# A fused cross-attention and mixture-of-experts kernel: early output projections in the last head pair, residual loads ahead of the shared weights, and one LayerNorm pass for x in place of two

### Which function is being tuned?

```python
def attention(ctx, latents, mask, ...):        # latents = _layernorm(x)
    c = layer_norm(ctx, ln_x_w, ln_x_b)
    latents = layer_norm(latents, ln_l_w, ln_l_b)
    q = latents @ Wq
    k, v = split(concatenate([c, latents], axis=1) @ Wkv)
    q = l2norm(q) * q_scale;  k = l2norm(k) * k_scale
    attn = softmax(where(mask, q @ k.T * 8.0, -big))       # 8 heads
    return layer_norm((attn @ v) @ Wo, ln_o_w, ln_o_b)

x = x + attention(ctx_1024, _layernorm(x), mask, ...)
h = _layernorm(x)
shared = silu(h @ shared_w1) * (h @ shared_w2) @ shared_w3          # 256 -> 1024 -> 256
scores = sigmoid(h @ router_w)                                      # 16 experts, the best 2 by scores + bias
routed = sum over the 2 chosen experts: gate * (silu(h @ w1) * (h @ w2) @ w3)   # 256 -> 256 -> 256
x = x + shared + routed
```

### What does the change do?

In stage A, x is normalised once: the scale of the two LayerNorms in a row is computed from the one variance v as 1/sqrt(v (1 + eps) + eps^2), and the buffer between the passes is gone. The context keeps its own single pass. In the last head pair the output of its first chunk is divided straight from the bank, the output projections of tiles 0 and 1 are issued after its two last phases and that of tile 2 after the last weighted values, and VectorE's stage C of tiles 0 and 1 is placed before and after the last tail addition, ahead of the last division. The residual tiles 2 and 3 and a quarter of the shared down weights are loaded before the last division, the rest of those weights after it. GpSimd's bias additions of tiles 0 and 1 move ahead of the last chunk's sums.

```diff
-    def cbanks(t, late=False):
-
-        i = 4 if t == 0 else 2 if t == EARLY and not late else 6
-        return bank[i], bank[i + 1]
+    def y_bank(t):
+
+        if t < EARLY:
+            return ring_bank(ring_at[("sum", NCH - 3 + t)])
+        return bank[2] if t == EARLY else bank[6]
 
+    def turn_bank(t):
+
+        return y_bank(t) if t < EARLY else bank[7]
...
-            wait(sp, x_used, t)
+            wait(sp, xnorm_ready, t)
...
-        for m in range(NCH - 3, NCH - 1):
-            spread_sums(m)
-            repeat_rec(m)
+        spread_sums(NCH - 3)
+        repeat_rec(NCH - 3)
+        w3_rows = sw3[0].rearrange("(u p) d -> p u d", p=P)
+        sp.wait_ge(o_ready, NCH - 1)
+        sp.dma_start(w3s[:, 0:2, :], w3_rows[:, 0:2, :]).then_inc(w3s_loaded, 16)
+        load_res(2)
+        load_res(3)
 
         sp.wait_ge(o_ready, NCH)
-        sp.dma_start(w3s[:, :, :], sw3[0].rearrange("(u p) d -> p u d", p=P)).then_inc(w3s_loaded, 16)
-        for t in range(2, TQ):
+        sp.dma_start(w3s[:, 2:, :], w3_rows[:, 2:, :]).then_inc(w3s_loaded, 16)
+        for t in range(4, TQ):
             load_res(t)
...
-        def deviations(made, count, ready):
+        def deviations(made, count, ready, twice=False):
 
             pool.wait_ge(made, count)
-            g.tensor_tensor(sd[:, :, :], mv[:, :, 1:2], eps[:, :, :], ALU.add)
+            if twice:
+                g.tensor_scalar(sd[:, :, :], mv[:, :, 1:2], 1.0 + LN_EPS, LN_EPS * LN_EPS, ALU.mult, ALU.add)
+            else:
+                g.tensor_tensor(sd[:, :, :], mv[:, :, 1:2], eps[:, :, :], ALU.add)
             g.drain()
             g.tensor_tensor(rs[:, :, :], sd[:, :, :], half[:, :, :], ALU.pow).then_inc(ready, 1)
...
-        deviations(var_ready, 1, rs_ready)
-        deviations(var_ready, 2, rs_ready)
+        deviations(var_ready, 1, rs_ready, True)
...
         def stage_a(t):
-            deviations(var_ready, 2 * t + 3, rs_ready)
-            if not (isinstance(t, int) and t == TQ - 1):
-                deviations(var_ready, 2 * t + 4, rs_ready)
+            deviations(var_ready, t + 2, rs_ready, not (isinstance(t, int) and t == TQ - 1))
...
+        def add_bias(t):
+
+            pool.wait_ge(xres_loaded[t % 2], 32 * (t // 2 + 1))
+            g.tensor_tensor(xres[:, t % 2, :, :], xres[:, t % 2, :, :], lno[:, 1, :].unsqueeze(1).to_broadcast([P, 2, D]),
+                            ALU.add).then_inc(xres_ready, 1)
+
+        def deviations_c(t):
+            for i in range(2):
+                deviations(cvar_ready, 2 * t + i + 1, crs_ready)
+            if t + 2 < TQ:
+                add_bias(t + 2)
 
         for m in range(NCH):
+            if m == NCH - 1:
+                pool.wait_ge(c_loaded, 48)
+                add_bias(0)
+                add_bias(1)
             n = TK * m
             if m >= 2:
                 pool.wait_ge(ring_made, ring_at[("sum", m - 2)] + 1)
@@ -544,11 +568,14 @@
                 pool.wait_ge(summed, ADDS * m + kt - 1)
                 g.tensor_tensor(acc[:, m % 2, :, :], acc[:, m % 2, :, :], prob[:, (n + kt) % PROBS, :, :],
                                 ALU.add).then_inc(summed, 1)
+            if m == NCH - 1:
+                deviations_c(0)
             pool.wait_ge(tail_ready, m + 1)
             pool.wait_ge(summed, ADDS * (m + 1) - 1)
             g.tensor_tensor(acc[:, m % 2, :, :], acc[:, m % 2, :, :], tail[:, :, :], ALU.add).then_inc(summed, 1)
 
 
+        deviations_c(1)
         pool.wait_ge(o_ready, NCH)
         g.memset(upper[:, :], 1.0)
         g.memset(allones[:, :], 1.0)
@@ -563,21 +590,8 @@
         g.drain().then_inc(d_consts, 1)
 
...
+        for t in range(2, TQ):
+            deviations_c(t)
...
             if kt == 0:
-                wait(pe, o_kept, m)
+                if m == NCH - 1:
+                    pe.wait_ge(o_ready, m)
+                else:
+                    wait(pe, o_kept, m)
...
+        def project_o(t):
+            if t == 0:
+                pe.wait_ge(c_loaded, 48)
+                pe.wait_ge(o_ready, NCH - 1)
+                pe.wait_ge(sum_kept, NCH - 2)
+            if t == TQ // 2:
+                pe.wait_ge(o_ready, NCH)
+            if t > EARLY:
+                pe.wait_ge(y_used, t)
+            for c in range(B):
+                for j in range(4):
+                    last = mm_(y_bank(t)[:, c * D:(c + 1) * D], on[:, t, c, j * P:(j + 1) * P], wo_sb[:, j, :],
+                               start=(c == 0 and j == 0), stop=(j == 3), skip_group_check=True)
+            last.then_inc(y_made, 1)
...
@@ -769,33 +801,25 @@
                     total(2 * i)
                 if f == 0 and i:
                     total(2 * i - 1)
+                if not more and f > PHASES:
+                    project_o(f - PHASES - 1)
 
         for i in range(PAIRS):
             stage_b(i)
         for a in range(BATCH):
             weigh(SLOTS * PAIRS - BATCH + a)
+        project_o(EARLY)
         total(NCH - 1)
...
-            if t >= EARLY:
+            if t == EARLY:
+                pe.wait_ge(o_ready, NCH)
+            if t > EARLY:
                 pe.wait_ge(xf_moved, t)
...
+            if g == 0 and u == 0:
+                pe.wait_ge(o_ready, NCH)
+            if g == 0 and u in (0, 2):
+                pe.wait_ge(w3s_loaded, 16 if u == 0 else 32)
             if u == 0:
                 wait(pe, ysh_added, g)
-                pe.wait_ge(w3s_loaded, 16)
...
-                m = 2 * i - 1 if f == 1 else 2 * i if f == PHASES + 1 else -1
+                m = 2 * i - 1 if f == 1 else 2 * i if f == PHASES + 1 and i + 1 < PAIRS else -1
...
         dve.wait_ge(x_loaded, 32)
         variances(xin_, var_ready)
         dve.wait_ge(rs_ready, 1)
-        normalise(xn_, xin_, x_used)
-        v.drain()
-        variances(xn_, var_ready)
-        dve.wait_ge(rs_ready, 2)
-        normalise(xn2_, xn_, xnorm_ready)
+        normalise(xn2_, xin_, xnorm_ready)
...
                 divide_qk(t - 1, 2 * t - 1, 1, True)
-            if not context:
-                dve.wait_ge(rs_ready, 2 * t + 3)
-                normalise(xn_, xin_, x_used)
-                v.drain()
-                variances(xn_, var_ready)
             sum_squares(2 * t, True, 2 * (2 * t))
-            dve.wait_ge(rs_ready, 2 * t + (3 if context else 4))
+            dve.wait_ge(rs_ready, t + 2)
             dve.wait_ge(xt_turned, 2 * t + 2)
-            normalise(xn2_, xin_ if context else xn_, xnorm_ready)
+            normalise(xn2_, xin_, xnorm_ready)
             divide_qk(t, 2 * t, 0, True)
...
-            if m == NCH - 1:
+            if m >= NCH - 2:
                 u = ring_at[("sum", m)]
                 dve.wait_ge(ring_made, u + 1)
                 v.reciprocal(rec[:, m % 2, :], ring_bank(u)[:, :])
@@ -1308,20 +1324,18 @@
...
+                if f == PHASES and not more:
+                    divide(2 * i)
                 for m, first in ((2 * i - 1, 0), (2 * i, PHASES)):
-                    if f == first + 1 and m >= 0:
+                    if f == first + 1 and 0 <= m < NCH - 2:
                         invert_sums(m)
-                    if f == first + 2 and m >= 0:
+                    if f == first + 2 and 0 <= m < NCH - 2:
                         divide(m)
...
         for i in range(PAIRS):
             stage_b(i)
-        add_tail(NCH - 1)
-        divide(NCH - 1)
-
-
         v.drain()
         dve.wait_ge(c_loaded, 48)
...
-            y = lambda c: cbanks(t)[0][:, c * D:(c + 1) * D]
+            y = lambda c: y_bank(t)[:, c * D:(c + 1) * D]
             dve.wait_ge(y_made, t + 1)
...
-        for t in range(FIRST + 1):
-            stage_c(t)
+        stage_c(0)
+        add_tail(NCH - 1)
+        stage_c(1)
+        divide(NCH - 1)
+        v.drain()
+        stage_c(EARLY)
```

More of the change, by code:

```diff
@@ L114, in build @@
     xin = sb("xin", [P, 2, D], stack=first)
-    xn = sb("xn", [P, 2, D], stack=first)
     xn2 = sb("xn2", [P, 2, D], stack=first)
@@ L133, in build @@
     prob = sb("prob", [P, PROBS, 2, QC], stack=early)
-    early.enter_context(nc.sbuf_tensor("rest_of_first", [P, (nc.sbuf_bytes_remaining - first_end) // 4], F32))
+    if nc.sbuf_bytes_remaining > first_end:
+        early.enter_context(nc.sbuf_tensor("rest_of_first", [P, (nc.sbuf_bytes_remaining - first_end) // 4], F32))
     att = ExitStack()
@@ L220, in build @@
     xs_zeroed = sem("xs_zeroed")
-    x_loaded, x_used, var_ready, rs_ready = sem("x_loaded"), sem("x_used"), sem("var_ready"), sem("rs_ready")
+    x_loaded, var_ready, rs_ready = sem("x_loaded"), sem("var_ready"), sem("rs_ready")
     xnorm_ready, xt_turned, xT_ready = sem("xnorm_ready"), sem("xt_turned"), sem("xT_ready")
@@ L529, in _ @@
         g.drain().then_inc(masks_made, 1)
-        with pool.Fori(1, TQ - 1) as t:
+        for t in range(1, TQ):
             stage_a(t)
-        stage_a(TQ - 1)
+        def add_bias(t):
[7 more added lines that the diff above has]
+                add_bias(t + 2)
         for m in range(NCH):
```

(12 more changed lines are left out.)

### What did one profiled run look like?

The page is one execution under the profiler, slowest core; times in us unless marked ns, Lnnn a source line. Parts: engine busy times, 40 slices in busy tenths (PEclk is TensorE's granted clock), DMA queues, the critical chain, the costliest instruction groups (busy, mean ns, idle before and its releaser), DMA issues.

```text
span 917.2 us, 13465 instructions
## 1 busy us (share of the span) xinstructions
PE 826.9 (90%) x4326; PEld 505.1 (55%) x4327; DVE 498.0 (54%) x948; ACT 343.8 (37%) x654; POOL 336.4 (37%) x266
## 2 busy tenths in 40 slices
PE   4999848999999999999999968999849999999986
PEld 2444315554545454545554454766425799999743
DVE  3888675767576766666673255647210333333334
ACT  2444404564545555555645501131000133333200
POOL 3111003655565646565666733310750000000255
PEclk9999957999999999999999988999979999999998
DMA  3002710000000000000002011293520022222243
GB/s 104 24 23 70 240 74 1 1 12 13 13 13 13 13 13 13 13 13 13 13 13 70 13 58 35 83 307 99 195 97 1 18 91 91 89 93 90 80 121 120
DMA packets 55700, 56.24 MB, mean 61 GB/s; under 512 B 12131, under 2 KB 50661, under 8 KB 55653
## 3 DMA queue, kind: packets, MB, share of 16 engines
q1 hardware_dynamic: 51428, 47.23, 16.4%
q0 software_dynamic: 3072, 8.39, 2.9%
q10 hardware_dynamic: 1152, 0.00, 0.1%
HBM read 36.86 MB, written 18.67 MB: 61 GB/s over the span
## 4 chain that ended last, share of the span: by engine, by line
PE 74%; issue 6%; DVE 6%; another core or an unknown queue 4%; ACT 4%; POOL 2%; DMA 2%; DVEq 1%; POOLq 0%; SPq 0%; ACTq 0%
PE bank L732 11%; PE bank L623 10%; PE bank L713 10%; PE bank L904 9%; PE bank L843 8%; PE bank L679 6%; PE bank L913 4%; PE bank L855 4%; PE bank L720 3%; ACT prob L1020 2%; PE bank L788 2%; DVE mx L1229 2%; PE bank L665 2%; PE bank L741 1%
## 5 line engine op out<-in xcount | busy, mean ns | idle before, releaser
L1229 DVE TENSOR_REDUCE mx<-bank 128x1 f32<-128x512 f32 x256 | 164.8, 685 | 66.7 <-PE bank L679 65.8
L1020 ACT ACTIVATE prob<-bank,zero 128x512 f32<-128x512 f32 x256 | 159.9, 689 | 102.3 <-PE bank L720 100.9
L545 POOL TENSOR_TENSOR acc<-acc,prob 128x1024 f32<-128x1024 f32 x64 | 153.4, 2396 | 26.1 <-ACT prob L1020 18.9
L732 PE MATMUL bank<-prob,vn 128*64 128x512 f32 x576 | 134.0, 600 | 0.0
L843 PE MATMUL bank<-xfT,w12s 128*128 128x512 f32 x256 | 118.1, 607 | 0.8 <-ACT xfT L1060 0.8
L597 POOL DMA_INDIRECT slot_result<-slot_results,posi x32 | 30.9, 966 | 197.9 <-DMA slot_results<-yo 183.2
L623 PE MATMUL bank<-wqkv,xT 128*128 128x512 f32 x208 | 92.5, 600 | 2.0 <-ACT xT L946 1.9
L904 PE MATMUL bank<-xsT,w_slot 128*128 128x128 f32 x752 | 91.9, 275 | 1.0 <-ACT xsT L1097 1.0
L904 PEld LDWEIGHTS bank<-xsT,w_slot 128*128 128x128 f32 x752 | 89.2, 191 | 6.0 <-ACT xsT L1097 1.5
L679 PE MATMUL bank<-k_hi,q_hi 64*128 64x512 f32 x256 | 67.3, 511 | 23.7 <-DVE mx L1229 19.6
L855 PE MATMUL bank<-w3s,gsh 128*128 128x256 f32 x256 | 65.9, 402 | 19.2 <-DVE gsh L1332 12.3
(11 more groups left out here) (155 smaller groups left out, 1091.5 us busy)
## 6 DMA issues: line engine op xcount, KB each, us to landing
w12r<-in_L_ffn_routed_w SPq DMA_DIRECT2D x32, 256.0 KB
slot_rows<-zrow SPq DMA_DIRECT2D x47, 128.0 KB, 1.9
xsl<-slot_rows SPq DMA_DIRECT2D x47, 128.0 KB, 2.0
slot_results<-yo SPq DMA_DIRECT2D x47, 128.0 KB, 1.7
w3r<-in_L_ffn_routed_w SPq DMA_DIRECT2D x16, 256.0 KB
rec<-row_sum_reciprocals SPq DMA_DIRECT2D x30, 128.0 KB, 2.8
xin<-in_x SPq DMA_DIRECT2D x16, 128.0 KB, 2.1
w12s<-in_L_ffn_shared_w SPq DMA_DIRECT2D x2, 1024.0 KB, 7.2
```

The costliest lines, as they stand in the source:

```text
L545: g.tensor_tensor(acc[:, m % 2, :, :], acc[:, m % 2, :, :], prob[:, (n + kt) % PROBS, :, :], ALU.add).then_inc(summed, 1)
L732: last = mm_(bank[O_BANK][rows, :], vn[:, kt, b, (2 * j + h) * DH:(2 * j + h + 1) * DH], prob[:, n % PROBS, h, :], start=(kt == 0), stop=( ...
L1020: a(prob[:, n % PROBS, h, :], bank[2 * (n % 2) + h][:, :], ACT.Exp, bias=bias).then_inc(probs_ready, 1)
L1229: v.tensor_reduce(mx[:, h, t, c:c + 1], ring_bank(u)[:, :], AX.X, ALU.max).then_inc(ring_used, 1)
```

### What were the times without the change?

| what | before |
|---|---|
| time, median of 3 runs | 919.87 us (919.58 to 921.45) |
| the profiled execution, its own time | 919.35 us |
| its span in the profile | 917.2 us |
| mean granted TensorE clock | 0.959 of full speed |
| TensorE matmuls busy | 826.9 us (90%) |
| VectorE busy | 498.0 us (54%) |
| ScalarE busy | 343.8 us (37%) |
| GpSimd busy | 336.4 us (37%) |

### What was expected?

The prediction took two stretches as bound by waits, the start and the end of attention. Their savings, 3 + 12 = 15 us, gave 905 us, with a range of 899 to 911.5 us.

### What happened to the run time?

The kernel now needs 1.8% less time.

The changed kernel takes 902.45 us (median of 9 runs, 901.23 to 908.59) and the kernel before 919.85 us in the same comparison (10 runs, 913.98 to 923.55): a ratio of 0.9816, 95% interval [0.9791, 0.9841]. Timed once more beside other kernels, where the kernel before took 924.18 us, the changed kernel took 903.95 us, a ratio of 0.9793 [0.9766, 0.982].

What follows compares the result with a forecast made beforehand.

Steps and rivals of the forecast that it cites:

- 3 us saved at the start: Start of stage A: the second LayerNorm pass, ending 3.05 us after the first, goes while TensorE waits; saving 3 us.
- 12 us at the end of attention: End of attention: projections and stage C of tiles 0 and 1 go earlier, so the first shared unit starts 12 us earlier.
- TensorE is nearly full, so the early projections delay the last sum by 12 us: Last attention phases: two projections and a wait delay scores and values 5 to 8 us, the third the sum 3.6 more.
- The wait for the chunk that is now divided directly: Last phases of attention: TensorE waits about 1 us for that chunk, counted within the 5 to 8 us delay.
- The first shared unit starts near 543 us, 12 us earlier: Behind attention: stage C of tiles 0 and 1 is already finished after the last sum at about 541 us.
- the later tiles of that stage gain nothing: Stage A: later tiles hide under projections that keep TensorE busy, so dropping the second pass pays nothing there.
- Everything behind shifts along: After attention: shared units keep TensorE busy, and the scatter starts earlier by as much as was gained.
- The feared second stop of VectorE and ScalarE: Ahead of the scatter: another stop like the 16.24 us one idles TensorE 16 us more, about 921 us; slower 0.03.
- The earlier residual loads: End of attention, around the shared units: the residual loads stop ending waits there; no separate size given.

### Why was the prediction right?

The forecast was 905 us, as 3 us saved at the start and 12 us at the end of attention. Measured were 902.45 us against 919.85 us. The medians lie 17.4 us apart, the two profiled executions 16.3 us. In their profiles the gain is 15.27 us by the fifth output projection, as 1.53 us at the start and 13.74 us at the end of attention. So the mechanism at the end of attention was right, and the sum came out as near as it did partly by luck: one term was 1.5 us too large and the other 1.7 us too small.

**The main cause.** The gain is made between the sum over partitions of the last head pair's first chunk ("the first sum") and the output projection of tile 4 (the fifth), a stretch that shrinks from 62.01 to 48.27 us, so by 13.74 us. Before, TensorE waited for the last division, projected three tiles, and waited again until VectorE had taken two of them through LayerNorm, residual sum and LayerNorm; the first shared unit started 26.12 us behind the start of the last reciprocal. Now it starts 1.81 us behind it. Both halves of the overlap are needed: with the projections and VectorE's passes moved back behind the last division, and all else of the change kept, the kernel came to 0.9954 of the time before, which is what the single LayerNorm pass gives alone (0.9961); with only VectorE's passes moved back it came to 1.002. The whole change with the two LayerNorm passes kept came to 0.9858, 13.1 us less than the kernel before, and its stretch was the same 48.27 us.

**"TensorE is nearly full, so the early projections delay the last sum by 12 us" was right.** The last sum starts 10.07 us later (537.80 against 527.73 us), and 11.60 us later counted from the first sum. Three projections of 3.72 us are 11.16 us of it. The wait for the chunk that is now divided directly had been put at 1 us and took 0.57 us. That chunk's product took 0.69 us although GpSimd was adding exponentials at the same time (from 511.46 to 521.33 us). Before, the product of the same chunk took 2.46 us beside GpSimd's additions, with its input copied to SBUF by ScalarE, and that of the chunk before it 1.24 us, also beside them:

```profile
499.81 1.24 DVE L1280 TENSOR_TENSOR on<-o_raw,rec 128x512 f32<-128x512 f32 x1 [4.80 <-DMA rec<-row_sum_reciprocals]
...
520.25 2.46 DVE L1280 TENSOR_TENSOR on<-o_raw,rec 128x512 f32<-128x512 f32 x1 [4.94 <-DMA rec<-row_sum_reciprocals]
```

The other 13 products of this form in the kernel before took 0.68 us each, and at all of them GpSimd was idle. The Trainium skill, SBUF — State Buffer, section "SBUF: two separate sides", says that VectorE and GpSimd exclude each other on a shared pair of ports for whole instructions, and that a VectorE instruction with two SBUF inputs takes part in this against a GpSimd operation that reads SBUF. The trace agrees: beside GpSimd's additions 1.24 and 2.46 us with two SBUF inputs, 0.69 us with one input in a bank.

**"The first shared unit starts near 543 us, 12 us earlier" was right.** It starts at 540.73 us, 14.24 us earlier; 1.53 us of that come from the start of the kernel, which the forecast counted apart, so 12.71 us are its own. The two VectorE passes that this takes out of the wait, put at about 7 us each, took 7.2 and 6.2 us before. What the sum left out is the clock in the shared units. It had priced the projections at full clock (3.6 us each in place of 13.5 us for three, of which a lower clock made 2.6 us: 48 matmuls at 0.280 us, where at full clock one takes 0.226 us). But the first two shared units also ran partly at the lower clock before, 9.25 us against 7.37 us now (3.67 + 3.70 us). These 1.9 us, less a new wait of 0.84 us between the two, bring the 12.71 us to the 13.74 us of the stretch. With the gaps closed the granted clock is 1.00 throughout the stretch.

**"3 us at the start" was the mis-sized term.** The forecast took the 3.05 us by which the second pass follows the first, and called them the time between their ends; these are 3.68 us apart (6.89 and 10.57 us), as the second pass took 1.36 us and the first 0.73 us. The 3 us hold all the same, since the single pass takes 1.37 us: the normalised tile is there 3.08 us earlier. Two things then took from it. TensorE's projections wait also for the small LayerNorm vectors, which land at 10.52 us, and ScalarE sat idle for 0.86 us until then. And the projections begin at the lower clock, which rose to full at 17.14 us and not with them: they ran at half speed for 5.64 us in place of 2.85 us, and the first 20 matmuls took 11.62 us in place of 10.24 us. The sum had no term for either. When the clock rises differs from profile to profile, between 14.23 and 17.14 us in six profiles of kernels with the single pass, and the 20 matmuls took from 10.26 to 11.62 us accordingly. By the first sum these six are 1.02 to 3.05 us ahead of the one profile of the kernel before; the changed kernel's two are 1.53 and 1.02 us ahead. That the later tiles of that stage gain nothing was right: each batch of 24 projections takes 10.30 us, before and after.

**"Everything behind shifts along" was right.** The gain is 15.27 us at the fifth projection, 15.82 us at the first expert slot, 15.84 us at the last one and 15.9 us in the span. The feared second stop of VectorE and ScalarE while GpSimd issues the scatter was no new one: the kernel before already had two pieces, of 11.69 and 16.24 us, of which the prediction knew one, and the changed kernel has two of 11.12 and 16.92 us. The earlier residual loads are what keeps the gain. With the residual tiles 2 and 3 loaded behind the shared down weights, GpSimd waited 4.78 us for tile 2, TensorE idled for 5.62 us and came back at the lower clock (mean 0.61 and 0.70 in the next two stretches of 5 us), and the kernel came to 0.9889 in place of 0.9816. The prediction had counted these loads only as waits that end earlier, and had no price for their absence.

**What stays open.** What the single pass is worth is shown only as a range. Put alone on the kernel before it saved 3.3 us (921.0 against 924.27 us); timed side by side, the changed kernel with two passes took 7.2 us more than the changed one (911.12 against 903.95 us), about a third of the whole gain of 20.2 us there, and only 1.5 us of that lie ahead of the routing. The rest falls in the two stretches with GpSimd's indirect DMAs, where the profiles of all the kernels differ by up to 4.7 us at the end (59.92 to 64.66 us from the last slot on). Whether the pass has to do with it or the place at which the engines' programs stop there was not tried. The Trainium skill, Runtime: NRT & Kernel Launch, section "Instruction fetch mechanics", says that an engine's program is refilled in blocks by a DMA and that this is mostly hidden; no run here shows whether the stops are such refills.

### What carries over to other kernels?

When a stage ends in a chain of one engine's work, a division and another engine's passes, look for tiles whose inputs are complete already, and move the whole chain of such a tile ahead of the last division, through every engine: moving TensorE's part alone (1.002 of the time before) was no gain, while moving both shortened the stretch by 13.7 us. Then look at what else such a tile needs, here a residual tile that lay behind a megabyte of weights in the DMA queue, since a wait of 5.6 us that opens in the new place costs the clock as well. Price a stretch of waits by the durations that the same instructions have elsewhere at full clock. Do not count on this where TensorE has just begun: of 3.08 us saved ahead of its first projections, 1.38 us were lost again at the lower clock. And add the profile's gains up step by step, since a right total can hide two errors that cancel.

### What did the runs show of the hardware that was not expected?

- TensorE's first projections run at the lower clock, and the rise to full clock did not come earlier when they began earlier: it came 2.85 us behind their start at 13.71 us before, and 5.64 us behind their start at 11.50 us after. A granted clock of 1.00 that is printed for the time ahead of the first clock record says nothing; the weight loads there take 0.34 us, and 0.19 us behind it.
- A VectorE product of 128 x 512 with one input in a bank took 0.69 us beside a GpSimd addition; the same size with both inputs in SBUF took 1.24 and 2.46 us beside one, and 0.68 us with GpSimd idle.
- While GpSimd issues 32 indirect DMAs, 0.96 us each with gaps of 0.30 us, ScalarE stood still for 11.78 and 17.07 us before the change, and for 11.21 and 17.76 us after, which the profile puts down to nothing on the core ("remote"). In all eight profiles there are two such stops, of 10.87 to 18.43 us, and the two together last 28.85 to 29.30 us each time; only where they fall differs. In the kernel before:

```profile
667.36 0.60 ACT L1087 ACTIVATE sil<-bank 128x512 f32<-128x512 f32 x1 [11.78 <-remote]
685.03 1.08 ACT L1087 ACTIVATE sil<-bank 128x512 f32<-128x512 f32 x2 [17.07 <-remote]
```
